# Counting the last node's edges: the source index split into 6 and 6 bits in place of 7 and 5, on two column sides of TensorE

## The chip, the cores and the metric

One core of one Trainium2 chip runs the program. The metric is the device time in microseconds of one execution, the median of several runs. The engines are named TensorE (PE; its weight loads PEld), VectorE (DVE), ScalarE (ACT), GpSimd (POOL) and SyncE (SP).

## The reference, cut to what matters

The layer is a banded attention over rows of 64 tokens, with a residual, and then a mixture of 4 experts for 4096 tokens whose router is a graph attention over 262144 random edges. The change touches only the graph part:

```python
h = (x_flat @ W_gat).reshape(M, HEADS, NUM_EXPERTS)
src = jnp.concatenate([edge_index[0], loops])
dst = jnp.concatenate([edge_index[1], loops])
e = jax.nn.leaky_relu(a_src[src] + a_dst[dst], negative_slope=0.2)
e_max = jax.ops.segment_max(e, dst, num_segments=M)
ee = jnp.exp(e - e_max[dst])
denom = jax.ops.segment_sum(ee, dst, num_segments=M)
msg = h[src] * (ee / (denom[dst] + 1e-16))[:, :, None]
agg = jax.ops.segment_sum(msg, dst, num_segments=M) + b_gat
```

M is 4096 here, while the edges name nodes up to 16383. An index beyond the last node is clamped when it is read, and an edge whose destination is beyond it is dropped from the sums. So most kept edges have node 4095, the last node, as their source. All of these carry the same source record; for each destination the kernel needs only how many there are.

## The kernel before, in words

The kernel runs the attention for pairs of tiles on all engines, while VectorE begins to sort the edges by destination between its attention steps. A sort key says which of three kinds an edge is: an ordinary one, one whose source is the last node, or one that is dropped. `last_node_edges` (line 1250) takes the destination out of each key of the second kind and splits it into its low bits (`spec[:, 0]`) and its high bits (`spec[:, 1]`), before the sort goes on over partitions.

After the sort begins the stage that matters here, written out by hand in each engine's program (`fused`). The ordinary edges, sorted, are worked on in 8 groups of 17 x 128 edges. For each group:

- GpSimd issues 17 indirect DMAs (line 594), which fetch the source record of each edge from DRAM. Its program is nothing but these 136 gathers, one after the other.
- VectorE waits for a group's records (`rec_in`, line 1515), then does `scans`, `row_scans`, `window_top` and `window_sum` (for the group before), `logits`, `low_hots` (the one-hot of the next group's destinations, line 1475), `messages` (line 1548) and `select`.
- TensorE turns that one-hot (line 1034), looks up the destinations' terms (line 1043), and scatters the messages onto a window of nodes (line 1050).

Between these steps stand the counts of the last node's edges, which need no gather. `n_hist` says how many sets of 16 key columns there are (29 in the profiled execution; up to 32 are unrolled, and from set 26 on each is guarded by a branch). One set is two halves of 8 columns. For each half VectorE makes two one-hots (lines 1280 and 1281), in one of two buffers, and TensorE does 8 matmuls (line 827) that add the outer products of the two one-hots into one PSUM region, `psC`, so that `psC[low, high]` becomes the number of such edges for that destination. `hist_oh` and `hist_free` hand the buffers back and forth. Eleven sets are placed ahead of the first group and three into each of groups 0 to 6: after `scans`, after `messages` (on TensorE between the first 8 and the last 9 columns of the scatter), and after `select`.

When group 6's scatter is done, a last matmul by zeros closes the sums (line 1099), and VectorE runs `last_node` (line 1579): it copies `psC` to `cntl` (partition = low 7 bits, column = tile of 128 nodes) and merges these edges into each node's maximum and sums. Group 7 follows, then the last stage (layer norm, the choice of two experts, the gated sum, the output).

Of the kernel before, what the change touches and what calls it, by code (L numbers as in the profile page):

```python
# [22 lines left out]
BF16 = mybir.dt.bfloat16  # L23
I32 = mybir.dt.int32
ALU = mybir.AluOpType
# [3 lines left out]
P = 128  # L29
# [31 lines left out]
HALF = HCOLS // 2  # L61
# [2 lines left out]
KEY_LAST = float(TOK * TOK)  # L64
KEY_DROP = float(2 * TOK * TOK)
HI = TOK // P
WIN = 6
PASSES = -(-HI // WIN)
BLOCKS = WIN * PASSES
TURNS = BATCHES * PASSES  # L70
# [29 lines left out]
def bcast(ap, at, n):  # L100

    wide = ap.unsqueeze(at)
    return wide.to_broadcast([n if d == at else m for d, m in enumerate(wide.shape)])


def build(nc, x, edges, w_in_t, w_out_t, w_gat, w1, w2, b2row, cols, rows, ident, band, iota, out):
    with ExitStack() as ctx:
        def sb(name, shape, dt=F32):
            return ctx.enter_context(nc.sbuf_tensor(name, shape, dt))
# [36 lines left out]
        esrc, edst, pick = (room[:, i * COLS:(i + 1) * COLS].bitcast(I32) for i in range(3, 6))  # L146
        rec_all = room[:, 0:BG * CH * REC].rearrange("p (c r) -> p c r", r=REC)
        oh_b = room[:, 2720:2720 + P * (CH + 1) // 2].bitcast(BF16).rearrange("p (n c) -> p n c", n=P)
        rhs2 = room[:, 3 * COLS:3 * COLS + CH * WIN * MSG].rearrange("p (c a b) -> p c a b", c=CH, a=WIN)
        PENS = 3 * COLS + CH * WIN * MSG  # L150
# [7 lines left out]
        spec = wide.bitcast(BF16).rearrange("p (k c) -> p k c", k=2)  # L158
# [48 lines left out]
        cntl = sb("cntl", [P, TILES])  # L207
# [23 lines left out]
        iota_b = sb("iota_b", [P, P, CH + 1], BF16)  # L231
# [18 lines left out]
        w_gap, w_exp = sb("w_gap", [P, 2, WIN, HEADS]), sb("w_exp", [P, 2, WIN, HEADS])  # L250
        w_old, w_add = sb("w_old", [P, WIN, AGG]), sb("w_add", [P, WIN, AGG])

        ohs_lo = [sb(f"ohs_lo_{h}", [P, P, HALF], BF16) for h in "ab"]
        ohs_hi = [sb(f"ohs_hi_{h}", [P, HI, HALF], BF16) for h in "ab"]

        ps = ctx.enter_context(nc.psum_tensor("ps", [P, 8, 512], F32))

# [66 lines left out]
        psD = ps[:, 5, 0:WIN * MSG]  # L324
        psFirst = ps[:, 5, 0:GROUPS + 1]
        psHot = ps[:, 6, 0:CH * WIN].rearrange("p (c a) -> p c a", a=WIN)
        psC = ps[:, 7, 0:HI]

        block = ctx.enter_context(nc.Block())

# [486 lines left out]
        def _(pe):  # L817
            pe.wait_ge(s_const, 16 * NCONST)
            pe.wait_ge(pool_step, 5)
            z16 = zf[:, 0:P // 2].bitcast(BF16)  # L820

            def count(q):

                for h in range(2):
                    hold(pe, hist_oh[h], q + 1)
                    for c in range(HALF):
                        mm = nc.tensor.matmul(psC, ohs_lo[h][:, :, c], ohs_hi[h][:, :, c], start=False, stop=False,  # L827
                                              skip_group_check=True)
                    mm.then_inc(hist_free[h], 1)

# [188 lines left out]

            by_width(pe, widest, turn_keys)  # L1020

            nc.tensor.matmul(psC, z16, z16[:, 0:HI], start=True, stop=False, skip_group_check=True)
            for h in range(2):
                pe.sem_inc(hist_free[h], 1)

# [28 lines left out]
            def fused(s):  # L1054
                first = isinstance(s, int)
                if first:
                    counts(0, 1, 2, 3)
                hold(pe, pens_done, s + 1)
                for g in range(BG):
                    for d in range(2):  # L1060
                        o = (g * 2 + d) * P
                        tr = nc.tensor.transpose(psPen[:, o:o + P], pens[:, g, d, :], idn[:, :])
                tr.then_inc(pens_ps, 1)
                if first:
                    pe.wait_ge(ffy_sb, UNITS + 1)
                    pe.wait_ge(frow_done, 1)
                    nc.tensor.matmul(psFirst, ones[0:1, :], frow_f[:, :], start=True, stop=True).then_inc(first_ps, 1)
                hold(pe, pens_sb, s + 1)
                turned_hots(s, 0)
                if first:  # L1070
                    counts(4)
                    pe.wait_ge(spans_done, 1)
                lookups(s, 0)
                if first:
                    counts(*range(5, FIRST_COUNTS))
                for g in range(BG):
                    counting = first and g + 1 < BG
                    hold(pe, tails, nth(s, g))
                    nc.tensor.transpose(psR[:, 0, :], reach[:, 0, :, CH - 1], idn[:, :])
                    nc.tensor.transpose(psR[:, 1, :], reach[:, 1, :, 0], idn[:, :]).then_inc(tails_ps, 1)  # L1080
                    if counting:
                        counts(counts_of(g, 0))
                    hold(pe, carry_row, nth(s, g))
                    nc.tensor.transpose(psB[:, 0, :], carry[0][:, 0:P], idn[0:HEADS, 0:HEADS])
                    nc.tensor.transpose(psB[:, 1, :], carry[1][:, 1:P + 1], idn[0:HEADS, 0:HEADS]).then_inc(carry_ps, 1)
                    if g + 1 < BG:
                        turned_hots(s, g + 1)
                        lookups(s, g + 1)
                    hold(pe, rhs2_done, nth(s, g))
                    hold(pe, oh_cast, nth(s, g))  # L1090
                    scatter(g, 0, HALF)
                    if counting:
                        counts(counts_of(g, 1))
                    scatter(g, HALF, CH).then_inc(scat, 1)
                    if counting:
                        counts(counts_of(g, 2))
                    if first and g == BG - 2:
                        later_counts(pe, n_hist, count)
                        nc.tensor.matmul(psC, z16, z16[:, 0:HI], start=False, stop=True,
                                         skip_group_check=True).then_inc(hist_done, 1)  # L1100

            fused(0)
# [4 lines left out]
        def _(dve):  # L1107
            step = Chain(dve, dve_step)
            v = nc.vector
# [140 lines left out]
            def last_node_edges(width):  # L1250

                cs = slice(0, width)
                step(v.tensor_scalar(pick[:, cs], KEYS[now][:, cs], 0.5, -KEY_LAST / 2, ALU.mult, ALU.add))
                step(v.tensor_scalar(esrc[:, cs], pick[:, cs], P - 1, None, ALU.bitwise_and))
                step(v.tensor_scalar(edst[:, cs], pick[:, cs], 7, None, ALU.arith_shift_right))
                step(v.tensor_copy(spec[:, 0, cs], esrc[:, cs]))
                step(v.tensor_copy(spec[:, 1, cs], edst[:, cs]))

# [13 lines left out]
            def one_hots_of_columns(q):  # L1272

                g = nc.s_assert_within(hist_first + q, 0, HQ - 1,
                                       skip_runtime_bounds_check_because="hist_first leaves room for UNROLLED sets, "
                                                                         "and hist_first + n_hist is at most HQ")
                for h in range(2):
                    cs = bass.ds(g * HCOLS + h * HALF, HALF)
                    dve.wait_ge(hist_free[h], q + 1)
                    v.tensor_tensor(ohs_lo[h][:, :, :], bcast(spec[:, 0, cs], 1, P), iota_b[:, :, 0:HALF], ALU.is_equal)  # L1280
                    v.tensor_tensor(ohs_hi[h][:, :, :], bcast(spec[:, 1, cs], 1, HI), iota_b[:, 0:HI, 0:HALF],  # L1281
                                    ALU.is_equal).then_inc(hist_oh[h], 1)

            at = Chain(dve, dve_attn)
# [294 lines left out]
            def last_node():  # L1579

                dve.wait_ge(hist_done, 1)
                top = mrun[:, 0:TILES, :]
                step(v.tensor_copy(cntl[:, :], psC))
                step(v.tensor_scalar(n1a[:, :], cntl[:, :], 0.5, FAR, ALU.is_lt, ALU.mult))
                step(leaky(step, n4b[:, :, :], bcast(lastrec[:, NF:REC], 1, TILES)))
                step(v.tensor_tensor(n4b[:, :, :], n4b[:, :, :], bcast(n1a[:, :], 2, HEADS), ALU.add))
                step(v.tensor_tensor(n4c[:, :, :], top, n4b[:, :, :], ALU.max))
                step(v.tensor_tensor(n4a[:, :, :], top, n4c[:, :, :], ALU.subtract))
                step(v.tensor_tensor(n4b[:, :, :], n4b[:, :, :], n4c[:, :, :], ALU.subtract))
                dve.sem_inc(last_gap, 1)  # L1590
                step(v.tensor_copy(top, n4c[:, :, :]))
                dve.wait_ge(last_e, 1)
                old = agg[:, 0:TILES, :]
                step(v.tensor_tensor(n4b[:, :, :], n4b[:, :, :], bcast(cntl[:, :], 2, HEADS), ALU.mult))
                step(v.tensor_tensor(by_head(old), by_head(old), bcast(n4a[:, :, :], 2, 1 + EXPERTS), ALU.mult))
                step(v.tensor_tensor(by_head(lastmsg), by_head(bcast(last5[:, :], 1, TILES)),
                                     bcast(n4b[:, :, :], 2, 1 + EXPERTS), ALU.mult))
                step(v.tensor_tensor(old, old, lastmsg, ALU.add))
# [171 lines left out]
```

## Time and profile before

| | us |
|---|---|
| median of 3 runs (553.98 to 554.79) | 554.49 |
| profiled execution: its own time | 555.65 |
| its span, first to last instruction | 553.7 |
| VectorE busy | 430.6 (78%) |
| TensorE busy, matmuls | 338.7 (61%) |
| ScalarE busy | 199.0 (36%) |
| GpSimd busy | 174.7 (32%) |

The span is what the views of the trace show; the execution's own time has a little more around it. A busy engine need not be the one that sets the end: the chain of waits, followed back from the last instruction, says which was waited for in each stretch. A duration in a timeline runs to the end of the instruction; the next one on VectorE can start before that.

### The profile page before, as it was taken

What the parts mean: (1) busy time and instruction counts of PE and PEld (TensorE: products, weight loads), DVE (VectorE), ACT (ScalarE), POOL (GpSimd) and SP (SyncE); (2) the same over time, 40 slices, a digit from 0 to 9 for tenths busy, and PEclk for the clock granted to TensorE, in tenths of its full rate; (3) what the DMA queues carried; (4) which work ended last, traced back from release to release, by engine and by line L of the source; (5) the groups of instructions that cost most, each with busy time, mean ns of one, the idle gap of its engine ahead of it and who ended that gap; (6) DMA issues with size and microseconds to landing.
All of it is one profiled execution on the core that took longest, in us unless ns stands there. A gap on an engine that the chain in (4) does not pass through costs nothing.

```text
span 553.7 us, 7547 instructions
## 1 busy us (share of the span) xinstructions
PE 338.7 (61%) x2525; PEld 262.5 (47%) x2526; DVE 430.6 (78%) x1102; ACT 199.0 (36%) x385; POOL 174.7 (32%) x189
## 2 busy tenths in 40 slices
PE   0636967879787686864568777766863755705000
PEld 0423644657456373642346555756762754704000
DVE  4679889798998987777776689897785595583596
ACT  2426566485655643321222142441340440400000
POOL 2043101011010102000000777777777777700400
PEclk9999967565555555555555555767776757656555
DMA  8200000000000000300001110000100010000012
GB/s 219 90 1 1 0 1 0 0 0 1 1 0 1 0 0 2 34 1 1 0 0 26 16 9 9 9 9 9 9 9 8 9 9 9 10 1 2 2 26 51
DMA packets 21472, 8.12 MB, mean 15 GB/s; under 512 B 17493, under 2 KB 21045, under 8 KB 21173
## 3 DMA queue, kind: packets, MB, share of 16 engines
q1 hardware_dynamic: 17077, 6.20, 4.9%
q0 software_dynamic: 4352, 1.40, 3.0%
q8 instruction: 21, 0.34, 0.3%
q14 instruction: 22, 0.18, 0.1%
HBM read 5.82 MB, written 1.77 MB: 14 GB/s over the span
## 4 chain that ended last, share of the span: by engine, by line
DVE 35%; POOL 26%; PE 21%; issue 10%; ACT 4%; DMA 1%; SPq 1%; DVEq 0%; POOLq 0%; ACTq 0%
POOL room L594 22%; DVE room L1195 10%; DVE room L1196 8%; PE ps L834 4%; PE ps L845 3%; PE ps L1050 3%; PE ps L946 2%; PE ps L1014 2%; DVE y_all L393 2%; DVE dense L1301 2%; PE ps L935 1%; POOL n1a L608 1%; DVE room L1548 1%; PE ps L964 1%; PE ps L898 1%
## 5 line engine op out<-in xcount | busy, mean ns | idle before, releaser
L594 POOL DMA_INDIRECT room<-node_records,idx x136 | 139.1, 1023 | 133.0 <-DMA idx<-sorted_src 91.9
L1195 DVE TENSOR_TENSOR room<-room 128x128 f32<-128x128 f32 (+3 forms) x223 | 88.0, 395 | 5.8
L1196 DVE TENSOR_TENSOR room<-room 128x128 f32<-128x128 f32 (+3 forms) x223 | 86.9, 390 | 0.0
L845 PEld LDWEIGHTS ps<-w_sb,hh 128*128 128x128 f32 x256 | 58.2, 324 | 7.3 <-issue 5.2
L845 PE MATMUL ps<-w_sb,hh 128*128 128x64 f32 x256 | 58.7, 410 | 0.0
L1050 PE MATMUL ps<-room,dense 128*128 128x144 f32 x272 | 50.0, 355 | 11.6 <-DVE room L1548 11.6
L1050 PEld LDWEIGHTS ps<-room,dense 128*128 128x128 f32 x272 | 47.1, 250 | 12.2 <-DVE room L1548 12.2
L570 POOL TENSOR_SCALAR var<-var 128x4 f32<-128x4 f32 x8 | 3.4, 423 | 155.6 <-ACT sq L677 155.6
L1034 PE MATMUL ps<-idn_b,room 128*128 128x128 bf16 x136 | 16.2, 313 | 29.4 <-DVE room L1475 28.2
L779 ACT CAST dense<-room 128x2176 f32<-128x2176 bf16 x8 | 33.6, 4206 | 0.0
L935 PE MATMUL ps<-idn,dense 128*128 128x128 f32 x64 | 16.1, 410 | 26.9 <-ACT dense L703 26.9
L1280 DVE TENSOR_TENSOR ohs_lo_a<-room,iota_b 128x1024 bf16<-128x1024 bf16 x29 | 20.0, 688 | 15.1 <-PE ps L827 9.3
L783 ACT ACTIVATE w_exp<-w_gap 128x48 f32<-128x48 f32 x8 | 1.9, 243 | 81.1 <-DVE w_gap L1566 81.1
L622 ACT ACTIVATE hh<-ps,col 128x512 f32<-128x512 f32 x32 | 22.0, 689 | 24.6 <-PE ps L834 24.6
L1034 PEld LDWEIGHTS ps<-idn_b,room 128*128 128x128 bf16 x136 | 14.2, 163 | 30.3 <-DVE room L1475 28.8
L935 PEld LDWEIGHTS ps<-idn,dense 128*128 128x128 f32 x64 | 11.0, 208 | 32.1 <-issue 32.0
L1014 PE MATMUL ps<-idn,room 128*128 128x128 f32 x28 | 9.6, 446 | 25.3 <-DVEq L1399 15.2
L827 PE MATMUL ps<-ohs_hi_a,ohs_lo_a 128*128 128x32 bf16 x232 | 19.9, 241 | 6.9 <-DVE ohs_hi_a L1281 6.9
L827 PEld LDWEIGHTS ps<-ohs_hi_a,ohs_lo_a 128*128 128x128 bf16 x232 | 17.7, 163 | 10.6 <-DVE ohs_hi_a L1281 10.4
L1548 DVE TENSOR_TENSOR room<-ps,msg 128x2448 f32<-128x2448 f32 x8 | 21.7, 2707 | 0.3
L775 ACT COPY dense<-ps 128x768 bf16<-128x768 bf16 (+1 forms) x24 | 16.8, 771 | 13.8 <-PE ps L1034 13.8
L834 PE MATMUL ps<-tT_late,w_sb 64*128 64x256 f32 x64 | 19.6, 711 | 2.7 <-ACT y_all L627 2.7
(296 smaller groups left out, 733.8 us busy)
## 6 DMA issues: line engine op xcount, KB each, us to landing
room<-node_records,idx POOLq DMA_INDIRECT x136, 2.4
room<-edges SPq DMA_DIRECT2D x2, 1024.0 KB, 8.0
x_sb<-x SPq DMA_DIRECT2D x1, 896.0 KB, 6.5
out<-t_sb SPq DMA_DIRECT2D x2, 352.0 KB, 3.1
node_records<-tab SPq DMA_DIRECT2D x1, 320.0 KB, 7.7
out<-t_sb SPq DMA_DIRECT2D x1, 320.0 KB, 2.9
w_sb<-w SPq DMA_DIRECT2D x1, 256.0 KB, 2.9
win<-w_in_t SPq DMA_DIRECT2D x1, 192.0 KB, 2.6
```

Source lines behind the costliest of these rows:

```text
L594: pool.indirect_dma_start(rec_all[:, g * CH + c, :], None, node_dram, bass.IndirectOffsetOnAxis(idx[:, g, c:c + 1], 0)).then_inc(rec_in[g] ...
L622: nc.scalar.activation(hh[:, e % 2, :, :], psF, ACT.Gelu, bias=col[:, COL_B1 + e:COL_B1 + e + 1]).then_inc(ff_sb, 1)
L779: nc.scalar.copy(oh_lo[g % 2], oh_b[:, :, 0:CH].rearrange("p n c -> p c n")).then_inc(oh_cast, 1)
L827: mm = nc.tensor.matmul(psC, ohs_lo[h][:, :, c], ohs_hi[h][:, :, c], start=False, stop=False, skip_group_check=True)
L834: nc.tensor.matmul(psF[:, c, :], w1_sb[rows_, e * FF:(e + 1) * FF], tokens_[rows_], start=True, stop=True).then_inc(ff_ps, 1)
L845: mm = nc.tensor.matmul(psZ[:, 2 * t + c, e % 2, :], hh[:, e % 2, c, t * P:(t + 1) * P], w2_sb[:, e * C:(e + 1) * C], start=False, stop=Tr ...
L935: tr = nc.tensor.transpose(psE[c][:, a, :], ev[:, a, :], idn[:, :])
L1034: tr = nc.tensor.transpose(psX[k][:, c - c0, :], oh_b[:, :, c], idn_b[:, :])
L1050: mm = nc.tensor.matmul(psD, oh_lo[g % 2][:, c, :], rhs2[:, c, :, :].rearrange("p a b -> p (a b)"), start=c == 0, stop=c == CH - 1, skip_g ...
L1195: v.tensor_tensor(olo, lo, hi, first).then_inc(sort_step, 1)
L1196: v.tensor_tensor(ohi, lo, hi, second).then_inc(sort_step, 1)
L1548: v.tensor_tensor(rhs2, bcast(psHot, 3, MSG), bcast(msg[:, :, :], 2, WIN), ALU.mult).then_inc(rhs2_done, 1)
```

## The change

The destination is split into 6 low and 6 high bits. Both one-hots of a half are then 64 wide (before: 128 and 32). A matmul has 64 stationary and 64 moving columns, and its result has 64 partitions; even columns of a half go to partitions 0 to 63 of `psC`, odd ones to partitions 64 to 127. `last_node` adds the two halves and puts them back into the order that `cntl` had.

```diff
-        ohs_lo = [sb(f"ohs_lo_{h}", [P, P, HALF], BF16) for h in "ab"]
-        ohs_hi = [sb(f"ohs_hi_{h}", [P, HI, HALF], BF16) for h in "ab"]
+        ohs_lo = [sb(f"ohs_lo_{h}", [P, SIDE, HALF], BF16) for h in "ab"]
+        ohs_hi = [sb(f"ohs_hi_{h}", [P, SIDE, HALF], BF16) for h in "ab"]
+        cnt_odd = sb("cnt_odd", [SIDE, SIDE])
+        cnt_all = sb("cnt_all", [SIDE, SIDE])
...
-        psC = ps[:, 7, 0:HI]
+        psC = ps[:, 7, 0:SIDE]
+        psC_of = [ps[h * SIDE:(h + 1) * SIDE, 7, 0:SIDE] for h in range(2)]
...
-                        mm = nc.tensor.matmul(psC, ohs_lo[h][:, :, c], ohs_hi[h][:, :, c], start=False, stop=False,
+                        mm = nc.tensor.matmul(psC_of[c % 2], ohs_lo[h][:, :, c], ohs_hi[h][:, :, c], start=False, stop=False,
...
-            nc.tensor.matmul(psC, z16, z16[:, 0:HI], start=True, stop=False, skip_group_check=True)
+            nc.tensor.matmul(psC, z16, z16[:, 0:SIDE], start=True, stop=False, skip_group_check=True)
...
-                step(v.tensor_scalar(esrc[:, cs], pick[:, cs], P - 1, None, ALU.bitwise_and))
-                step(v.tensor_scalar(edst[:, cs], pick[:, cs], 7, None, ALU.arith_shift_right))
+                step(v.tensor_scalar(esrc[:, cs], pick[:, cs], SIDE - 1, None, ALU.bitwise_and))
+                step(v.tensor_scalar(edst[:, cs], pick[:, cs], 6, None, ALU.arith_shift_right))
...
-                    v.tensor_tensor(ohs_lo[h][:, :, :], bcast(spec[:, 0, cs], 1, P), iota_b[:, :, 0:HALF], ALU.is_equal)
-                    v.tensor_tensor(ohs_hi[h][:, :, :], bcast(spec[:, 1, cs], 1, HI), iota_b[:, 0:HI, 0:HALF],
+                    v.tensor_tensor(ohs_lo[h][:, :, :], bcast(spec[:, 0, cs], 1, SIDE), iota_b[:, 0:SIDE, 0:HALF], ALU.is_equal)
+                    v.tensor_tensor(ohs_hi[h][:, :, :], bcast(spec[:, 1, cs], 1, SIDE), iota_b[:, 0:SIDE, 0:HALF],
...
-                step(v.tensor_copy(cntl[:, :], psC))
+                step(v.tensor_copy(cnt_odd[:, :], psC_of[1]))
+                step(v.tensor_tensor(cnt_all[:, :], psC_of[0], cnt_odd[:, :], ALU.add))
+                by_tile = cnt_all[:, :].rearrange("p (t two) -> p two t", two=2)
+                for b in range(2):
+                    step(v.tensor_copy(cntl[b * SIDE:(b + 1) * SIDE, :], by_tile[:, b]))
```

`SIDE` is 64, `HALF` 8, `HI` 32 and `P` 128; the matmul that closes the sums is widened like the one that clears them.

## Rows read from the trace of the kernel before

**Rows 1.** The page: the chain's shares by engine; one of the costliest groups.
```profile
DVE 35%; POOL 26%; PE 21%; issue 10%; ACT 4%; DMA 1%; SPq 1%; DVEq 0%; POOLq 0%; ACTq 0%
...
L594 POOL DMA_INDIRECT room<-node_records,idx x136 | 139.1, 1023 | 133.0 <-DMA idx<-sorted_src 91.9
```

**Rows 2.** Chain of waits, 440 to 500 us: start us, us, engine, output, line.
```profile
462.48 2.38 DMA room<-node_records,idx
...
464.88 0.24 DVE zr L1516
...
488.39 0.24 DVE zr L1516
```

**Rows 3.** Timeline of GpSimd, 300 us on: start us, us [idle before, releaser].
```profile
312.21 1.47 POOL L594 DMA_INDIRECT room<-node_records,idx  x1 [0.30 <-issue]
...
365.07 2.05 POOL L594 DMA_INDIRECT room<-node_records,idx  x1 [0.30 <-issue]
...
437.55 1.02 POOL L594 DMA_INDIRECT room<-node_records,idx  x1 [0.30 <-issue]
...
448.88 2.03 POOL L594 DMA_INDIRECT room<-node_records,idx  x1 [0.30 <-issue]
...
483.77 0.94 POOL L594 DMA_INDIRECT room<-node_records,idx  x1 [0.30 <-issue]
```

**Rows 4.** Timeline of TensorE, 412 to 510 us, neighbours of one line merged.
```profile
412.57 2.44 PE L1050 MATMUL ps<-room,dense 128*128 128x144 f32 x18
...
454.50 4.21 PE L1050 MATMUL ps<-room,dense 128*128 128x144 f32 x16 [0.72 <-DVE room L1548]
...
462.35 0.69 PE L827 MATMUL ps<-ohs_hi_b,ohs_lo_b 128*128 128x32 bf16 x8
465.69 0.27 PE L1079 MATMUL ps<-idn,reach 128*4 128x128 f32 x1 [2.64 <-DVE reach L1520]
...
475.79 6.56 PE L1050 MATMUL ps<-room,dense 128*128 128x144 f32 x34 [0.72 <-DVE room L1548]
...
498.16 7.30 PE L1050 MATMUL ps<-room,dense 128*128 128x144 f32 x34 [7.20 <-DVE room L1548]
```

**Rows 5.** Timeline of VectorE, 300 to 450 us.
```profile
311.99 0.28 DVE L1281 TENSOR_TENSOR ohs_hi_a<-room,iota_b 128x256 bf16<-128x256 bf16 x1
312.19 0.68 DVE L1280 TENSOR_TENSOR ohs_lo_b<-room,iota_b 128x1024 bf16<-128x1024 bf16 x1
312.79 0.29 DVE L1281 TENSOR_TENSOR ohs_hi_b<-room,iota_b 128x256 bf16<-128x256 bf16 x1
...
364.95 1.35 DVE L1475 TENSOR_TENSOR room<-lo_b,iota_b 128x2304 bf16<-128x2304 bf16 x1
...
377.05 0.22 DVE L1516 COPY zr<-room 128x68 f32<-128x68 f32 x1
...
442.61 0.28 DVE L1516 COPY zr<-room 128x68 f32<-128x68 f32 x1 [4.05 <-DMA room<-node_records,idx]
...
448.74 1.35 DVE L1475 TENSOR_TENSOR room<-lo_b,iota_b 128x2304 bf16<-128x2304 bf16 x1
```

**Rows 6.** Lines 1280, 1281 and 827: duration ns min/median/max, first and last start us.
```profile
L1280 DVE TENSOR_TENSOR ohs_lo_a<-room,iota_b x29: 666/692/716, 311.4 to 459.4; 128x1024 bf16<-128x1024 bf16 x29
...
L1281 DVE TENSOR_TENSOR ohs_hi_a<-room,iota_b x29: 281/286/340, 312.0 to 460.0; 128x256 bf16<-128x256 bf16 x29
...
L827 PE MATMUL ps<-ohs_hi_a,ohs_lo_a x232: 218/241/262, 312.3 to 462.3; 128*128 128x32 bf16 x116
```

**Rows 7.** Timeline of VectorE, 440 to 515 us.
```profile
466.98 0.18 DVE L1561 TENSOR_TENSOR w_new<-w_new,ps 128x24 f32<-128x24 f32 x1
...
482.42 0.19 DVE L1583 COPY cntl<-ps 128x32 f32<-128x32 f32 x1 [5.27 <-PE ps L1099]
482.65 0.18 DVE L1584 TENSOR_SCALAR n1a<-cntl 128x32 f32<-128x32 f32 x1
```

**Rows 8.** Busy time of each engine in stretches; after them the granted clock.
```profile
476.00:482.40 6.40, 6.37 (x35) 6.16 (x35) 1.12 (x2) 2.46 (x1) 4.73 (x5) 0.67 0.10 11
```

More of the change, by code:

```diff
@@ L66 @@
 HI = TOK // P
+SIDE = 64
 WIN = 6
@@ L1098, in fused @@
                         later_counts(pe, n_hist, count)
-                        nc.tensor.matmul(psC, z16, z16[:, 0:HI], start=False, stop=True,
+                        nc.tensor.matmul(psC, z16, z16[:, 0:SIDE], start=False, stop=True,
                                          skip_group_check=True).then_inc(hist_done, 1)
```

## The prediction

> **What bounds the kernel now.** I read the page first: the engine shares of the chain and the costliest groups [rows 1]. VectorE is on 35% of the chain, GpSimd on 26%, nearly all of that the 136 gathers of line 594. Then the chain in order of time [rows 2]: up to 462 us it is gather after gather. The 119th gather (the last of edge group 6, counted from 0) starts at 462.48, its records land at 464.86, and VectorE takes them up at 464.88. From there one serial chain goes to the end: group 6's logits, its scatter on TensorE, `last_node` (482.42 [rows 7] to 488.39), group 7, the last stage. The 136th gather starts at 483.77 [rows 3]; landing 2.38 later [rows 2], that is 486.15, before group 7 starts at 488.39 [rows 2], so it isn't a bound.
>
> So two things set the end here: when the 119th gather is issued, and how long the chain after 464.88 is. The counts of the last node's edges lie wholly ahead of 464.88 on both engines: TensorE's last eight count matmuls start at 462.35 and take 0.69 [rows 4]. VectorE waited for the records in four groups (the last but one 4.05 us [rows 5]), so its counting there is covered.
>
> **Why the counts still matter: they hold up gathers.** Left alone a gather takes 0.94 to 0.95 us and the next starts 0.30 later, so 1.25 us each [rows 3]. The group row has 139.1 us for 136 [rows 1]: 139.1 - 136 x 0.945 = 10.6 us too much, all of it before 450 us. The timelines of GpSimd and VectorE side by side say who does it. The gather at 365.07 takes 2.05, to 367.12; the one-hot of line 1475 began at 364.95 and ended at 366.30, 0.82 before [rows 3, 5]. The gather at 448.88 ends at 450.91, and that one-hot, 448.74 plus 1.35, ends 0.82 before. The gather at 312.21 ends at 313.68; line 1280's one-hot, 312.19 plus 0.68, ends 0.81 before [rows 3, 5]. So a gather that starts while such a one-hot runs waits for its end, and then needs 0.82 more. With 0.945 as the free length, the delay is what of the VectorE instruction is left 0.125 us after the gather's start.
>
> Of the 10.6 us, five gathers behind line 1475 (the first at 365.07, the last at 448.88) are over by 5.07; a sixth early one, and short ones behind other instructions, by about 0.9; the rest, 4.6 us, are 17 gathers behind lines 1280 and 1281 (the first at 312.21, over by 0.53, the last at 437.55, over by 0.08 [rows 3]).
>
> The Trainium skill (SBUF — State Buffer, Who interferes with whom) says that a VectorE instruction with two SBUF inputs blocks a GpSimd instruction that reads SBUF, but infers that descriptor generation is left alone by a tensor_tensor, since that needs the write interface. By the second remark the counts would cost the gathers nothing and the forecast would be the first rival below; the ends at 0.82 us say otherwise.
>
> **The change, part by part.** (1) *One-hots.* A half of a set is now 512 and 512 elements in place of 1024 and 256. The old ones take 0.69 and 0.285 us [rows 6]; per element (0.69 - 0.285) / 768 = 0.53 ns, so 512 take 0.42. The next one starts 0.60 after a large one (312.19, 312.79) and 0.20 after a small one (311.99, 312.19 [rows 5]), so by the same line 0.33 after 512: a half 0.67 in place of 0.80, and 58 halves 8 us less of VectorE. On the path that is worth nothing directly, since VectorE waits for records anyway.
>
> The delays are what counts. A gather comes every 1.25 us; an instruction of length d delays it if the gather starts in the instruction's first d - 0.14 (the 0.125, and a little for a gather that starts with it and goes first), by half of that on average: (d - 0.14)^2 / 2.5. That is 0.121 for 0.69, 0.008 for 0.285, 0.031 for 0.42. A half goes from 0.129 to 0.062, 58 halves from 7.5 to 3.6 us. The trace has 4.6, not 7.5 (the two engines aren't in random step), so the gain is 2.4 (the same ratio on 4.6) to 3.9; I take 3.0, nearer to the trace. Bounds: 0 and 4.6.
>
> (2) *Line 1475 comes earlier.* In groups 3 to 5 VectorE starts from the landing of the records (442.61 for group 5 [rows 5]), so line 1475 stands at a fixed distance behind the landing. Two halves lie between: it comes 2 x 0.135 = 0.27 earlier, its end too, and the delay of 1.08 at 448.88 becomes 0.81, and the same twice more. That is 0.8. In the groups before, VectorE was late (group 2's records are taken up at 377.05 without a wait [rows 5]); there the delays were 0.3, 0, 1.1 and 1.1 and would be 0.59 each on average by the same formula, 0.1 less in sum. Together 0.9; bounds: 2.9 (no delay left in groups 3 to 5) and -2.2 (all six from group 0 on at their full 1.21: 6 x 1.21 - 5.07).
>
> So the 119th gather is issued about 3.9 us earlier, and the whole serial chain with it.
>
> (3) *Matmuls.* 464 with 64 stationary columns and 64 moving in place of 128 and 32, by turns on two column sides. Before, eight take 0.69 us [rows 4]. Even so the counts would be hidden: TensorE ends them at 463.04 and is next needed 2.6 us later, at 465.69. So faster matmuls give 0. What slower ones cost is the rival below.
>
> (4) *`last_node`.* One copy of 32 elements (0.19, next start 0.23 later) becomes a copy of 64 from PSUM, an add of 64 with one input in PSUM, and two copies of 32 on 64 partitions. An add of 24 from PSUM takes 0.18 [rows 7]. I take 0.26, 0.26, 0.21, 0.21 from start to start, less 0.23: +0.7 us, all on the chain, since VectorE stands there with nothing else before group 7. Bounds +0.5 and +1.0. The wider clearing matmul and the other mask and shift are the same instructions on the same shapes, or 32 columns more: 0.
>
> (5) *TensorE's clock in the tail.* The scatters of groups 6 and 7 took 6.56 and 7.30 us for 34 instructions [rows 4], the first at a mean granted clock of 0.67 [rows 8], a mixture of 1.2 and 2.4 GHz. Rows at one level: 16 in 4.21 (0.263 each) after idle time, 18 in 2.44 (0.136) after steady work [rows 4]. So one scatter is 4.6 to 8.9. The order of work ahead of these two doesn't change, only its hour; I take 0, with 1.5 either way as likely.
>
> **Sum.** -3.0 - 0.9 + 0.7 = -3.2 us. The profiled execution took 555.65 (span 553.7 and 1.95 around): 552.45. The median of the runs is 1.16 lower: 554.49 - 3.2 = **551.3 us**.
>
> **Rivals.** (a) *The gathers' issue doesn't move*: the delays are set by something else, or the freed time falls where no gather waits. Left is `last_node`: 554.49 + 0.7 = 555.2. For it: 4.6 is less than chance would make it. Against: the three ends at 0.82. Chance 0.10.
>
> (b) *Line 1475 falls into the worst step*: each from group 0 on holds a gather by 1.21, 2.2 more than now, which eats the 2.4 that the counts give at the least: 554.49 - 0.2 + 0.7 = 555.0. For it: a shift of the start by a tenth decides between 1.2 and 0. Against: the shift in groups 3 to 5 has a known sign. With a colder clock in both scatters (up to 2.4 and 1.6 more, which from the forecast gives 555.3) as a case of the same size: 0.11 together.
>
> (c) *The counts become the bound, slower.* If a matmul can't start before the one on the other column side is through, each costs its whole 0.24 us [rows 6] in place of about 0.06 when queued: 48 per group, 8.6 us more, against some 4 us of VectorE's idle time. From 0.14 us per matmul on, TensorE comes late to group 6's tails (32 x 0.08 = 2.6). At 0.24 each group is 4.6 us late; over six groups some 28: 582. Against: two sides write different partitions, and eight run in 0.69 now. Chance 0.06. The Trainium skill (TensorEngine Tiling (Array Packing), Key Properties) says that a change of tiling mode drains TensorE; no row here shows it. By that each burst pays twice, some tenths, which TensorE's 2.6 us cover.
>
> **Chances and range.** Forecast 0.73 (gain between 1.1 and 6), (a) 0.10, (b) 0.11, (c) 0.06. A difference under 0.2% (1.1 us) is about what a measurement can't tell from none: from the cases, with a few hundredths of (a) and (b) on either side of that bound: faster 0.74, within 0.18, slower 0.08. The forecast's own range: a gather term from -6 to -1.5 gives, with `last_node`, 549.2 to 553.7; some of the clock's 1.5 either way, and the near ends of (a) and (b), make it 548.4 to 554.3.
>
> **What would show it.** Right: the gathers' total falls from 139.1 to about 135 us, the row of line 1516 for group 6 moves from 464.88 to about 461, no gather behind lines 1280 and 1281 is over by more than 0.3, `last_node` grows by 0.7. Wrong: that total stays (step 1 or 2), VectorE takes up group 6 with no wait for the DMA (step 3), or the two scatters together leave 13.9 us by more than 1.5 (step 5).

## The result and the profile after

What the change splits is the index of the destination, not of the source as the title has it. The changed kernel takes 552.40 us (median of 10 runs, 550.30 to 553.65) against 554.54 for the kernel before beside it (10 runs, 552.70 to 555.02): ratio 0.9960, 95% interval 0.9945 to 0.9975, 2.1 us faster. Run again on another occasion (`after_again`, 12 runs) it took 550.82 against 553.45, ratio 0.9948 (0.9927 to 0.9970).

The profiled execution took 550.30, the fastest of its ten, with a span of 548.5. So its trace overstates the gain, by a faster TensorE as shown below. The page first, the lines that answer to [rows 1]; line numbers are 4 higher in the changed kernel (the gathers are line 598, the counting one-hots 1284 and 1285, the one-hot of the destinations 1479):

```profile
DVE 33%; POOL 25%; PE 23%; issue 10%; ACT 4%; DMA 1%; SPq 1%; DVEq 0%; POOLq 0%; ACTq 0%
...
L598 POOL DMA_INDIRECT room<-node_records,idx x136 | 135.3, 995 | 132.8 <-DMA idx<-sorted_src 91.7
...
L1284 DVE TENSOR_TENSOR ohs_lo_a<-room,iota_b 128x512 bf16<-128x512 bf16 x29 | 12.2, 421 | 21.4 <-PE ps L831 16.8
```

The 136 gathers take 135.3 us in place of 139.1, and the counting one-hots 421 ns each, as interpolated. The chain of waits of the changed kernel, 440 to 500 us, beside [rows 2] (`cnt_odd` is the first of the four new instructions of `last_node`):

```profile
458.76 2.31 DMA room<-node_records,idx
...
461.10 0.23 DVE zr L1520
...
472.22 4.43 PE ps L1054 x34
...
476.72 0.24 DVE cnt_odd L1587
...
483.51 0.24 DVE zr L1520
```

Group 6 is taken up at 461.10 in place of 464.88, 3.8 us earlier. Its scatter takes 4.43 in place of 6.56. From the copy of the counts to group 7 it is 6.8 us in place of 6.0: four instructions in `last_node` in place of one. The timelines of GpSimd and of VectorE, beside [rows 3] and [rows 5]:

```profile
317.86 1.20 POOL L598 DMA_INDIRECT room<-node_records,idx  x1 [0.30 <-issue]
...
402.39 1.77 POOL L598 DMA_INDIRECT room<-node_records,idx  x1 [0.30 <-issue]
...
423.44 1.43 POOL L598 DMA_INDIRECT room<-node_records,idx  x1 [0.30 <-issue]
...
445.21 1.77 POOL L598 DMA_INDIRECT room<-node_records,idx  x1 [0.30 <-issue]
```

```profile
401.98 1.35 DVE L1479 TENSOR_TENSOR room<-lo_b,iota_b 128x2304 bf16<-128x2304 bf16 x1
...
438.93 0.24 DVE L1520 COPY zr<-room 128x68 f32<-128x68 f32 x1 [3.88 <-DMA room<-node_records,idx]
...
444.81 1.35 DVE L1479 TENSOR_TENSOR room<-lo_b,iota_b 128x2304 bf16<-128x2304 bf16 x1
```

The same arithmetic holds: the gather at 445.21 ends at 446.98, 0.82 after the one-hot of 444.81 ended at 446.16; at 402.39 too (404.16 and 403.33). Behind the counting one-hots no gather is over its free 0.945 us by more than 0.26 any more (the one at 317.86; before, 0.53). VectorE still waits for the records, 3.88 us for group 5. TensorE, beside [rows 4], and the granted clock of group 6's scatter, beside [rows 8]:

```profile
457.93 0.75 PE L831 MATMUL ps<-ohs_hi_a,ohs_lo_a 128*64 128x64 bf16 x8
458.49 0.67 PE L831 MATMUL ps<-ohs_hi_b,ohs_lo_b 128*64 128x64 bf16 x8
...
472.22 4.43 PE L1054 MATMUL ps<-room,dense 128*128 128x144 f32 x34 [0.74 <-DVE room L1552]
...
493.30 6.89 PE L1054 MATMUL ps<-room,dense 128*128 128x144 f32 x34 [7.21 <-DVE room L1552]
```

```profile
472.20:476.70 4.50, 4.46 (x35) 4.25 (x35) 1.37 (x2) 2.72 (x1) 3.28 (x5) 1.00 0.09 11
```

This run's scatter of group 6 had the full 2.4 GHz throughout (1.00, before 0.67). Its 2.1 us, and 0.4 of the other scatter, are why the profiled run lies so low: 3.8 (gathers) - 0.8 (`last_node`) + 2.5 (clock) = 5.5, beside the 5.2 us by which the span is shorter.

### The profile page after: what moved, and what is told of

Same layout as the page of the kernel before. It is cut to its first block, busy times and chain, and to the rows that moved or that the text cites. A ratio compares the mean times of both kernels' runs of the same rounds, so it can differ in the third digit from the quotient of the medians.

```text
span 548.5 us, 7550 instructions
## 1 busy us (share of the span) xinstructions
PE 342.9 (63%) x2525; PEld 261.4 (48%) x2526; DVE 423.4 (77%) x1105; ACT 198.7 (36%) x385; POOL 170.9 (31%) x189
## 4 chain that ended last, share of the span: by engine, by line
DVE 33%; POOL 25%; PE 23%; issue 10%; ACT 4%; DMA 1%; SPq 1%; DVEq 0%; POOLq 0%; ACTq 0%
POOL room L598 22%; DVE room L1199 9%; DVE room L1200 7%; PE ps L849 4%; PE ps L838 4%; PE ps L1054 2%; PE ps L950 2%; PE ps L1018 2%; DVE y_all L397 2%; DVE dense L1305 2%; PE ps L939 1%; PE ps L968 1%; PE ps L915 1%; POOL n1a L612 1%; DVE room L1552 1%
## 5 line engine op out<-in xcount | busy, mean ns | idle before, releaser
L598 POOL DMA_INDIRECT room<-node_records,idx x136 | 135.3, 995 | 132.8 <-DMA idx<-sorted_src 91.7
L849 PEld LDWEIGHTS ps<-w_sb,hh 128*128 128x128 f32 x256 | 59.3, 330 | 7.3 <-issue 5.2
L849 PE MATMUL ps<-w_sb,hh 128*128 128x64 f32 x256 | 60.0, 417 | 0.0
L1054 PE MATMUL ps<-room,dense 128*128 128x144 f32 x272 | 48.8, 349 | 11.6 <-DVE room L1552 11.6
L1054 PEld LDWEIGHTS ps<-room,dense 128*128 128x128 f32 x272 | 45.5, 242 | 12.9 <-DVE room L1552 12.2
L1284 DVE TENSOR_TENSOR ohs_lo_a<-room,iota_b 128x512 bf16<-128x512 bf16 x29 | 12.2, 421 | 21.4 <-PE ps L831 16.8
L831 PE MATMUL ps<-ohs_hi_a,ohs_lo_a 128*64 128x64 bf16 x232 | 21.4, 318 | 6.1 <-DVE ohs_hi_a L1285 6.0
L831 PEld LDWEIGHTS ps<-ohs_hi_a,ohs_lo_a 128*64 128x64 bf16 x232 | 16.2, 211 | 11.9 <-DVE ohs_hi_a L1285 9.6
```

The lines of the kernel that those rows point to most:

```text
L598: pool.indirect_dma_start(rec_all[:, g * CH + c, :], None, node_dram, bass.IndirectOffsetOnAxis(idx[:, g, c:c + 1], 0)).then_inc(rec_in[g] ...
L831: mm = nc.tensor.matmul(psC_of[c % 2], ohs_lo[h][:, :, c], ohs_hi[h][:, :, c], start=False, stop=False, skip_group_check=True)
L849: mm = nc.tensor.matmul(psZ[:, 2 * t + c, e % 2, :], hh[:, e % 2, c, t * P:(t + 1) * P], w2_sb[:, e * C:(e + 1) * C], start=False, stop=Tr ...
L1054: mm = nc.tensor.matmul(psD, oh_lo[g % 2][:, c, :], rhs2[:, c, :, :].rearrange("p a b -> p (a b)"), start=c == 0, stop=c == CH - 1, skip_g ...
```

## The experiments

The working theory: a gather waits for a VectorE instruction that is running with both inputs in SBUF; the change shortens those, pays 0.8 us in `last_node`, and TensorE's clock in the last two scatters does not follow from the change. The rivals are in the expectations, which stood before each run. Ratios are to the kernel before in the same runs.

### Shorter one-hots alone

```diff
-                    v.tensor_tensor(ohs_lo[h][:, :, :], bcast(spec[:, 0, cs], 1, P), iota_b[:, :, 0:HALF], ALU.is_equal)
+                    for o in (0, P // 2):
+                        v.tensor_tensor(ohs_lo[h][:, o:o + P // 2, :], bcast(spec[:, 0, cs], 1, P // 2),
+                                        iota_b[:, o:o + P // 2, 0:HALF], ALU.is_equal)
```

> The kernel before, with one edit: the 1024-element one-hot of line 1280 is made by two instructions of 512 elements. Matmuls, last_node and everything else stay as before; VectorE has slightly more to do (0.33 + 0.33 + 0.20 from start to start in place of 0.60 + 0.20 per half). Theory (a gather waits for the VectorE one-hot that is running when it starts, so shorter instructions hold it for less): delays behind the counts fall from 4.5 us to about 3, those behind the one-hot of the destinations stay near 5.4 since it doesn't come earlier; the gathers' total falls from 139.1 to about 137.5, time 1 to 2 us below the kernel before, some 553. Rival (the length of the instructions doesn't matter, the gain came from VectorE being done earlier, or from the matmuls): total and time as before or up to 0.5 us longer, 554.5 to 555.

Measured: 552.39 (12 runs), ratio 0.9979 (0.9962 to 0.9997), 1.1 us faster (0.2 to 2.1 by the interval). From the page of this kernel:

```profile
L594 POOL DMA_INDIRECT room<-node_records,idx x136 | 135.8, 999 | 133.0 <-DMA idx<-sorted_src 91.8
```

The kernel before with nothing changed but the length of one instruction, and more work for VectorE, has 135.8 us of gathers. The rival falls: the length counts, by itself, without matmuls of another shape. The expectation for the total was 1.7 us too high: behind the counting one-hots 2.0 us are left, where about 3 were expected, and behind the one-hot of the destinations 4.4, where 5.4 were expected to stay.

### Without the joining of the two sides

```diff
-                step(v.tensor_copy(cnt_odd[:, :], psC_of[1]))
-                step(v.tensor_tensor(cnt_all[:, :], psC_of[0], cnt_odd[:, :], ALU.add))
-                by_tile = ...
-                for b in range(2):
-                    step(v.tensor_copy(cntl[b * SIDE:(b + 1) * SIDE, :], by_tile[:, b]))
+                step(v.tensor_copy(cntl[:, :], psC[:, 0:HI]))
```

> The changed kernel, with one edit: last_node takes 32 columns of the counts with one copy, as before, in place of the four instructions that add the two sides and put them in order (so the counts that it uses are incomplete and in another order). Theory (the added steps stand alone on the chain): 0.8 us below the changed kernel, about 551.6, and the stretch from the end of group 6's scatter to group 7's first copy falls from 6.8 to 6.0 us. Rival (the steps are hidden behind the last gathers): 552.4, as the changed kernel.

Measured: 550.48 (8 runs), ratio 0.9944 (0.9924 to 0.9963); 551.6 was expected. The timeline of VectorE:

```profile
478.11 0.19 DVE L1587 COPY cntl<-ps 128x32 f32<-128x32 f32 x1 [5.27 <-PE ps L1103]
...
484.08 0.23 DVE L1520 COPY zr<-room 128x68 f32<-128x68 f32 x1
```

From the copy to group 7 it is 6.0 us, 0.8 less than in the changed kernel, and nothing waits in between. The trace settles the size; the times can't, since the interval overlaps that of the changed kernel (0.9927 to 0.9975 over its two occasions).

### TensorE kept busy ahead of the last two scatters

```diff
+                    if first and g == BG - 2:
+                        keep_warm(9)       # 9 matmuls of zeros, 128 x 512, after the carry transposes
+                    if first and g == BG - 1:
+                        keep_warm(18)
```

> The changed kernel, with matmuls on zeros added in TensorE's idle time ahead of the scatters of groups 6 and 7 (9 and 18 matmuls of 512 columns after the two carry transposes). Theory (the extra 2.2 us by which the changed kernel's profiled run lies below its median, and the spread of the runs, is TensorE's clock in these two scatters, which the change doesn't set): both scatters run at about 0.136 us per instruction, 4.5 to 5.2 us each in place of 6.6 to 7.3; time 548 to 549, and a narrower spread than 550.3 to 553.7. Rival (the clock in the scatters follows from the change, or doesn't follow from the work just before): scatters stay at 4.4 and 6.9 us, time 552.4 or above.

Measured: 548.43 (6 runs, 546.36 to 550.17), ratio 0.9906 (0.9881 to 0.9932). Its timeline of TensorE:

```profile
471.99 4.43 PE L1054 MATMUL ps<-room,dense 128*128 128x144 f32 x34 [1.04 <-DVE room L1562]
...
492.95 4.43 PE L1054 MATMUL ps<-room,dense 128*128 128x144 f32 x34 [0.43 <-DVE room L1562]
```

Both scatters run at the higher level (granted clock 1.00), and the time falls as expected. In this trace the clock follows from what TensorE did before; the rival falls. The narrower spread did not come: 3.8 us from the fastest to the slowest, beside 3.4 and 5.4 in the two sets of runs without. Whether the clock makes the spread stays open, since only the profiled run shows its scatters.

> The kernel before with the same added matmuls on zeros. Theory: both scatters 4.5 to 5.2 us; time 550 to 551.5. The difference to the changed kernel with the same addition is the change without the clock: by the two profiles 3.8 us from the gathers less 0.8 for last_node, so 3.0 us; if the profiled run's gathers were lucky too, nearer to 2. Rival (the change's gain is a clock effect): with the clock held, both kernels take the same time within 0.7 us.

Measured: 550.03 (6 runs), ratio 0.9938 (0.9920 to 0.9957). Here too both scatters take 4.43 us in the profiled run, and the medians of the two kernels with zero matmuls differ by 1.6 us. The expectation named 3.0, or nearer to 2, and within 0.7 for the rival; with six runs each, spread over 546.36 to 550.17 and 548.82 to 551.02, the times by themselves exclude neither end, and that the gain is not the clock rests on the gathers below. VectorE's timeline shows one thing more:

```profile
485.69 0.23 DVE L1526 COPY zr<-room 128x68 f32<-128x68 f32 x1 [1.44 <-DMA room<-node_records,idx]
```

Once group 6's scatter is short, the records of group 7 can be what comes last: VectorE waited 1.44 us for them.

### Operands in PSUM: the delays taken away

```diff
+                    dve.wait_ge(ffy_sb, UNITS + 1)
+                    step(v.tensor_copy(iota_raw..., iota_b...bitcast(F32)[:, 0:SIDE, 0:HALF // 2]))   # 64 x 8 table to PSUM
...
-  ... bcast(spec[:, 0, cs], 1, SIDE), iota_b[:, 0:SIDE, 0:HALF], ALU.is_equal)
+  ... bcast(spec[:, 0, cs], 1, SIDE), iota_ps, ALU.is_equal)
```

> The changed kernel, with one edit: the counting one-hots take the 64 x 8 table that they compare with from PSUM (copied there once, in a bank that only VectorE uses by then), so that each has one input in SBUF in place of two. Theory (a gather waits for a running VectorE instruction because both of that instruction's inputs are in SBUF): no gather is over its free length behind lines 1284 and 1285 any more; these delays were 3.0 us in three traces of the changed one-hots, so the gathers' total falls from 135.2 to about 132.2 and the time by about 3 us against the changed kernel (ratio to the kernel before near 0.990), if the one-hots keep their 0.42 us. If PSUM makes them slower (up to 0.6 us), VectorE comes later in the first groups and some of it is lost. Rival (any VectorE instruction of that length holds a gather, or the delay only follows from both starting at the same events): total stays at 135, time as the changed kernel.

Measured: 548.42 (6 runs), ratio 0.9922 (0.9899 to 0.9945). From its page:

```profile
L600 POOL DMA_INDIRECT room<-node_records,idx x136 | 131.9, 970 | 133.0 <-DMA idx<-sorted_src 91.8
...
L1286 DVE TENSOR_TENSOR ohs_lo_a<-room,ps 128x512 bf16<-128x512 bf16 x29 | 12.1, 417 | 19.7 <-PE ps L833 18.9
```

The one-hots keep their length (417 ns against 421). Of the first 119 gathers 19 start inside one of them (21 in the changed kernel's first profile), yet none of the 19 is over, and the total is 3.4 us below that profile's 135.3, where 3.0 had stood behind these one-hots. Both rivals (any instruction of that length; a delay that only follows from a common start) fall: it is the second input in SBUF. The time came down by less than expected: by the ratios (0.9960 and 0.9948 for the changed kernel) it is 1.4 to 2.1 us below the changed kernel, where about 3 were expected; the intervals of the ratios leave room for 3.

> The changed kernel, with one edit: the one-hot of the destinations (line 1479 there) takes the low bits from PSUM for groups 0 to 6 (all tables hold the value plus one, so that the bits of two 16-bit values can be copied as one 32-bit number; one more copy of 72 elements per batch). Theory: the delays behind this line (3.0 to 3.7 us in three traces) vanish up to group 6, total 132 to 132.5, time about 3 us below the changed kernel less 0.3 for the copy. Rival: total and time as the changed kernel.

Measured: 549.34 (6 runs), ratio 0.9928 (0.9906 to 0.9951). Its page, and the one-hot of the destinations by line:

```profile
L600 POOL DMA_INDIRECT room<-node_records,idx x136 | 133.8, 984 | 133.0 <-DMA idx<-sorted_src 91.8
```

```profile
L1481 DVE TENSOR_TENSOR room<-ps,iota_b x7: 1349/1350/1351, 321.5 to 444.0; 128x2304 bf16<-128x2304 bf16 x7
```

Seven one-hots of 1.35 us with their bits from PSUM hold up no gather, though 7 gathers start inside them. The total is 1.3 us above the expected 132.5: one other instruction (a one-hot of 816 elements, 1.01 us) caught a gather for 0.8, and the counting one-hots cost 3.4. By the ratios the time is 1.1 to 1.8 us below the changed kernel, where 2.7 were expected.

> Both of these edits, and the matmuls on zeros ahead of the last two scatters. Theory: the gathers take little over 136 x 0.945 = 128.5, say 129.5; against the changed kernel with the zero matmuls (548.4) 5 us less, 543 to 544, unless VectorE, which waited for the records only from group 3 or 4 on, now comes late (then 545 to 546). Rival (the gathers' delays are one thing, whichever instruction causes them, and another instruction takes over): 547 to 548.

Measured: 543.44 (6 runs, 542.25 to 544.82), ratio 0.9823 (0.9800 to 0.9846): 9.8 us below the kernel before, the fastest kernel here. Its page, and one line of TensorE's timeline:

```profile
L602 POOL DMA_INDIRECT room<-node_records,idx x136 | 129.7, 954 | 132.9 <-DMA idx<-sorted_src 91.7
```

```profile
466.11 6.10 PE L1058 MATMUL ps<-room,dense 128*128 128x144 f32 x34 [0.76 <-DVE room L1567]
```

The gathers are at 129.7 of a least possible 128.5. In this run the nine zero matmuls did not bring group 6's scatter to the higher clock throughout (6.10 us at a granted clock of 0.72), so they don't do it reliably.

### One column side

```diff
-                        mm = nc.tensor.matmul(psC_of[c % 2], ohs_lo[h][:, :, c], ohs_hi[h][:, :, c], ...
+                        mm = nc.tensor.matmul(psC_of[0], ohs_lo[h][:, :, c], ohs_hi[h][:, :, c], ...
...
-                step(v.tensor_copy(cnt_odd[:, :], psC_of[1]))
-                step(v.tensor_tensor(cnt_all[:, :], psC_of[0], cnt_odd[:, :], ALU.add))
+                step(v.tensor_copy(cnt_all[:, :], psC_of[0]))
```

> The changed kernel, with one edit: all count matmuls write partitions 0 to 63, so one column side of TensorE does them all; last_node copies the one sum in place of copying one side and adding the other. Theory (TensorE ends its counts well before it is needed, so the two sides give nothing): time as the changed kernel within 0.5 us, the eight matmuls of a half at most 1.2 us apart in place of 0.55 to 0.74, VectorE's waits for them longer. Rival (the two sides are what makes the 64-column matmuls bearable): halves over 1.2 us, VectorE takes up groups without waiting for the records, time 1 us or more above the changed kernel.

Measured: 559.37 (6 runs), ratio 1.0106 (1.0080 to 1.0132); the changed kernel beside it 550.82. The rival holds, and the theory's "two sides give nothing" falls. The timelines of TensorE and of VectorE:

```profile
460.56 1.21 PE L831 MATMUL ps<-ohs_hi_a,ohs_lo_a 128*64 128x64 bf16 x8
461.59 1.14 PE L831 MATMUL ps<-ohs_hi_b,ohs_lo_b 128*64 128x64 bf16 x8
462.66 2.47 PE L1054 MATMUL ps<-room,dense 128*128 128x144 f32 x18
465.06 1.21 PE L831 MATMUL ps<-ohs_hi_a,ohs_lo_a 128*64 128x64 bf16 x8
466.09 1.14 PE L831 MATMUL ps<-ohs_hi_b,ohs_lo_b 128*64 128x64 bf16 x8
```

```profile
461.94 0.43 DVE L1284 TENSOR_TENSOR ohs_lo_a<-room,iota_b 128x512 bf16<-128x512 bf16 x1 [0.83 <-PE ps L831]
...
463.55 0.22 DVE L1520 COPY zr<-room 128x68 f32<-128x68 f32 x1
```

Eight matmuls take 1.03 us from half to half (460.56, 461.59), 0.128 each. In the changed kernel it was 0.55 (0.56 at 457.93 and 458.49), 0.069 each, for the same 64 by 64 columns and at the same granted clock of 1.00 in both stretches. The starts of the single matmuls say how: on one side they follow each other at 0.12 us, and on two sides it is a pair, one matmul on each side with starts about 0.01 us or less apart, that comes every 0.12 us (458.119 and 458.121, then 458.245 and 458.248). So it isn't that a matmul alone got faster; two run at a time.

With one side VectorE takes up no group with a wait for the DMA any more. Counted from the first gather, it takes up group 0 5.5 us later than in `after_again`, group 3 9.2 and group 6 4.7. The 119th gather starts at 456.37, so group 6's records were there about 4.8 us before the take-up (an estimate with the 2.4 us of [rows 2] from a gather's start to its landing). And TensorE ends its counts at 467.2, where in the changed kernel that is 459.2, before group 6 is taken up: group 6's scatter starts 13.7 us after the take-up in place of 10.9 in `after_again`. The 4.7 and these 2.8 make 7.5 us, beside 8.5 by the medians.

### The kernel before and the changed one once more

> The kernel before, unchanged, for one more profile. The two traces of its gathers so far (this kernel, and the one with zero matmuls behind the same counts) have 139.1 and 138.0 us. Theory (the profile on which the prediction stood was at the upper end of the kernel before's own spread, so the gain from the gathers was overstated): 137.5 to 138.5, with 4 to 4.7 us behind line 1475. Rival (139.1 is typical): 138.8 to 139.5.

> The changed kernel again, beside the one before, for a second profile and more runs on the chip of the one-sided kernel. Theory (the gain is the gathers' delays, about 3.0 us less on the mean of the traces, less 0.8 for last_node): 2.2 us below the kernel before, gathers 135.2 in total, the two scatters anywhere from 4.4 to 7.8 us each. Rival (the gain is the profiled run's 3 us of clock): within 1 us of the kernel before.

Measured: before 553.67 in one run; after 550.82 against 553.45, ratio 0.9948. The two pages, before and after:

```profile
L594 POOL DMA_INDIRECT room<-node_records,idx x136 | 138.1, 1015 | 133.0 <-DMA idx<-sorted_src 91.8
```

```profile
L598 POOL DMA_INDIRECT room<-node_records,idx x136 | 136.9, 1007 | 133.0 <-DMA idx<-sorted_src 91.8
```

The kernel before came out as expected (137.5 to 138.5). The changed one's gathers did not: 136.9 in place of 135.2, of which 1.1 us lie behind the 119th gather, where the chain no longer runs over them.

With the two zero-matmul kernels and the one without joining there are three traces with the old counts and four with the new ones. Matching the timelines of GpSimd and VectorE as the prediction does, over the first 119 gathers (all delays: their durations less 0.945 each; us):

| trace | behind the counts | behind the destinations' one-hot | all delays | first gather to group 6's take-up |
|---|---|---|---|---|
| before | 4.5 | 5.4 | 10.6 | 160.4 |
| `before_again` | 5.1 | 3.8 | 9.4 | 159.2 |
| `x4_warm_before` | 4.3 | 3.0 | 7.9 | 157.7 |
| after | 3.0 | 3.0 | 6.7 | 156.5 |
| `x2_no_join` | 2.8 | 3.7 | 6.9 | 156.7 |
| `x3_warm_after` | 3.1 | 2.6 | 6.5 | 156.3 |
| `after_again` | 2.7 | 4.0 | 7.3 | 157.0 |

On the mean: counts 4.6 and 2.9, the destinations' one-hot 4.1 and 3.3, all 9.3 and 6.8. The theory of an unlucky first profile holds: 10.6 was the highest of three. So the gathers give 2.5 us, by the delays and by the last column alike, `last_node` takes 0.8, net 1.7, beside 2.1, 2.6 and (with the zero matmuls) 1.6 by the medians.

## Why the prediction was right or wrong

551.3 was forecast, 552.4 measured, inside the range of 548.4 to 554.3, and faster by 2.1 us where 3.2 was said. The mechanism is shown; the term for the counts was mis-sized, the one for line 1475 came out by luck, and the clock moved by more than was allowed for in the profiled run.

(1) *The counts' delays, 3.0 forecast.* The price per instruction (0.42 us, 0.33 apart) came out, but the delays fell by 1.7, from 4.6 to 2.9, less than the lower end of 2.4. The failing step is the choice between the trace and the formula. The formula for two engines in random step gave 7.5 and 3.6; the old counts lay far below theirs, at 4.6, and I scaled the new ones down by the same ratio. The new ones came to 2.9, near the formula's 3.6. Scaling a formula by the one trace that contradicts it was the error; 4.6 - 3.6 = 1.0 was an end that should have stood. The same 512-element one-hots cost 3.4 in `x6_lo_psum` and 1.7 in `x8_one_side`, so neither number is a fixed price. Why the old counts stay below random step is open.

(2) *Line 1475, 0.9 forecast.* The mean of the traces has 0.8 (4.1 to 3.3), but that is luck. The one-hot does stand closer to the take-up, as forecast (in group 5, 5.88 us behind it in place of 6.13), and the delay of 1.09 at 448.88 did become 0.82 (at 445.21). Yet 0.8 was to come from groups 3 to 5 and 0.1 from those before; on the mean of the traces groups 3 to 5 give 0.2 (2.15 to 1.96) and the others 0.6 (1.9 to 1.4). Single traces go from 2.6 to 5.4: the forecast stands on a quantity that moves by over 2 us from run to run with the same kernel, and the first profile's 5.4 was its upper end.

(3) *Matmuls, 0 forecast.* Right for the change as made: VectorE still waits for the DMA in the late groups. But "faster matmuls give 0" hid how little was left. Rival (c) put the point from which TensorE comes late at 0.14 us per matmul, and one column side with 0.128 is enough: the estimate took the 32 matmuls of one group's tails, while the lateness is there from group 0 on and runs through all groups, 8.5 us in the end. The two sides are a condition of the gain. Rival (c)'s own mechanism, a matmul that waits for the one on the other side, is the reverse of what the pairs show.

(4) *`last_node`, 0.7 forecast*: 0.8, in full on the chain.

(5) *Clock, 0 within 1.5 forecast*: by the prediction's own sign (the two scatters leave 13.9 us by more than 1.5) this step was wrong in the profiled run, with 11.3 us, 2.5 less. In `after_again` they took 6.65 and 6.88 us, 0.3 less in sum. That both scatters at the higher clock would be worth 4.7 us was in the rows (34 x 0.136 = 4.6 each), and the range allowed 1.5.

Rival (a), that gathers don't wait for a tensor_tensor, is out by three runs: shorter ones alone save 1.1 us, and the same ones with one input in PSUM save all of their delay. The trace agrees with the rule of the Trainium skill (SBUF — State Buffer, Who interferes with whom) that a VectorE instruction with two SBUF inputs contends with a GpSimd instruction that reads SBUF. Its inference that a tensor_tensor spares descriptor generation can't be carried over to these gathers, which read their indices from SBUF and are delayed by up to 1.1 us each; whether the reading of the indices or the writing of descriptors waits, no run here separates. Rival (b), the worst step, did not come: behind the destinations' one-hot the changed kernel's traces have 2.6 to 4.0 us, not 6 x 1.21.

## What to carry to other kernels

Where GpSimd issues indirect DMAs back to back and the chain runs over them, look at the VectorE instructions that run meanwhile: a tensor_tensor with both inputs in SBUF, as the one-hots here, can hold the gather that starts inside it until it has ended. Give such an instruction one operand from PSUM, in a bank that no other engine uses then, before making it shorter: here that gave the whole delay back (about 3 us for each of two kinds of one-hot), shortening a third of it. And before splitting a narrow matmul, count the slack of TensorE over all its matmuls, and keep both column sides at work: 0.06 us more on each was enough to turn 2.6 us faster into 5.9 slower.

## What was not expected of the hardware

- 16-bit one-hots take the same time with one operand in PSUM: 417 ns against 421 for 512 elements, 1350 against 1350 to 1402 for 2304.
- Matmuls of 64 by 64 columns come every 0.12 us on one column side and two every 0.12 us when they alternate between two, while each one's weight load has the same recorded length (median 216 to 217 ns) in both kernels.
- Nine zero matmuls in 3.1 to 3.6 us, with 4.6 to 5.1 us of transposes, small matmuls and waits behind them, left the scatter at the full clock in two traces and not in the third (4.43, 4.43 and 6.10 us).
